# The stage of the ends folded into the edge stage, in a fused window-attention and graph-expert kernel

### Which function is being tuned?

```python
x = x + conv_ref(_ln_c(x), ...)                      # two window attentions, the second shifted
t = _to_tokens(x); x_flat = _ln_t(t)
h = (x_flat @ W_gat).reshape(M, HEADS, NUM_EXPERTS)  # 4 heads x 4
src = concatenate([edge_index[0], arange(M)]); dst = concatenate([edge_index[1], arange(M)])
e = leaky_relu((h * att_src).sum(-1)[src] + (h * att_dst).sum(-1)[dst], 0.2)
ee = exp(e - segment_max(e, dst)[dst])
alpha = ee / (segment_sum(ee, dst)[dst] + 1e-16)
agg = segment_sum(h[src] * alpha[:, :, None], dst) + b_gat
scores = _layernorm(agg, ln_gamma, ln_beta).reshape(M, HEADS, NUM_EXPERTS).mean(1)
topk_s, topk_i = top_k(scores, 2); w = softmax(topk_s)
out = sum over experts ei: where(topk_i == ei, w, 0).sum(-1) * (gelu(x @ W1[ei] + b1[ei]) @ W2[ei] + b2[ei])
x = t + out
```

### Which lines change?

- In `edges` SyncE issues the loads of the keys, of the raw destinations and of the first tokens ahead of the four loads of the experts' weights; VectorE waits for the weights only at its first use of a bias.
- The constants of `ends` (9 in all now) are made by GpSimd at the start of `edges`, and the zero rows behind `state_rows` are stored then.
- The row numbers (`end_rows()`) are computed between the last chunk's expert outputs and its math; the carry (`carried()`) behind the last math. Both read the counts, the first starts and the last state where they are in SBUF. The banks of the experts and counts are used again.
- GpSimd gathers the rows to mend when all stores of states have landed.
- The table of rows stays in an SBUF tensor that `edges` and `combine` share. The block `ends`, four DRAM tensors, three stores, four loads and one further store and load of the table are gone.

```diff
         @block.sync
         def _(sp):
-            sp.dma_start(w1[:, :, :], W1.rearrange("e p f -> p e f")).then_inc(s_w, 16)
-            sp.dma_start(w2[:, :, :, :].rearrange("p e h d -> p (e h) d"), W2.rearrange("e (h p) d -> p (e h) d", p=P)).then_inc(s_w, 16)
...
             load_keys(0, 0)
             load_keys(1, 1)
             load_raw(0, 0)
             load_x(0, 0)
+            sp.dma_start(w1[:, :, :], W1.rearrange("e p f -> p e f")).then_inc(s_w, 16)
+            sp.dma_start(w2[:, :, :, :].rearrange("p e h d -> p (e h) d"), W2.rearrange("e (h p) d -> p (e h) d", p=P)).then_inc(s_w, 16)
...
+            sp.wait_ge(s_c, CONSTANTS)
             sp.dma_start(state_rows[SORTED:SORTED + P, :], zero[:, 0:NROW]).then_inc(s_z, 16)
-            sp.wait_ge(s_step, mark["ends"])
-            sp.dma_start(end_rows, endi[:, :]).then_inc(s_out, 16)
-            sp.wait_ge(s_out, 16)
+            chunks(sp, body)
+            sp.wait_ge(s_z, 16)
             sp.wait_ge(s_new, 16)
...
-            sp.dma_start(last_state, O[1][:, TC, :]).then_inc(s_end, 16)
-            sp.dma_start(first_start, fmin[:, :]).then_inc(s_end, 16)
-            sp.wait_ge(s_hs, CHUNKS)
-            sp.dma_start(hist_out, hist[:, :]).then_inc(s_end, 16)
-            sp.wait_ge(s_end, 48)
...
         @block.vector
...
-            dve.wait_ge(s_c, 2)
-            dve.wait_ge(s_w, 64)
+            dve.wait_ge(s_c, CONSTANTS)
...
             def outputs(b, i):
                 c = 2 * i + b
+                if first_of(b, i):
+                    dve.wait_ge(s_w, 64)
...
                 outputs(b, i)
+                if last_of(b, i):
+                    end_rows()
                 st.k = 0
                 math(b, i, at + C)
                 assert st.k == M
+                if last_of(b, i):
+                    carried(O[b])
...
         @block.gpsimd
...
             chunks(pool, body)
+
+            pool.wait_ge(s_end, mark["row"])
+            for b in range(2):
+                pool.wait_ge(s_st[b], 16 * CHUNKS // 2)
             pool.wait_ge(s_z, 16)
             pool.indirect_dma_start(old[:, :], None, state_rows, bass.IndirectOffsetOnAxis(ap=ri[:, 0:1], axis=0)).then_inc(s_old, 16)
-            pool.wait_ge(s_step, mark["new"])
+            pool.wait_ge(s_end, mark["new"])
             pool.indirect_dma_start(state_rows, bass.IndirectOffsetOnAxis(ap=ri[:, 0:1], axis=0), new[:, :], None).then_inc(s_new, 16)
...
         @block.tensor
...
             chunks(pe, body)
+
+            pe.wait_ge(s_hs, CHUNKS)
+            pe.wait_ge(s_c, CONSTANTS)
+            pe.matmul(hbank[0][:, 0:HI], tri[:, :], hist[:, :], start=True, stop=True)
+            pe.matmul(hbank[1][:, 0:HI], ones[:, :], hist[:, :], start=True, stop=True).then_inc(s_pe, 1)
...
 def combine(...)
-            sp.dma_start(ix[:, :], end_rows).then_inc(s_ix, 16)
...
-            pool.wait_ge(s_ix, 16)
```

More of the change, by code:

```diff
@@ L1142, with edges @@
 RING = 8
-def edges(nc, sorted_keys, node_rows, edge_index, tnT, W1, b1, W2, b2, state_rows, expert_out, last_state, first_start, hist_out):
+CONSTANTS = 9
+EH = GDIM // GHEADS
+VCH = NROW - LCH
+def edges(nc, sorted_keys, node_rows, edge_index, tnT, W1, b1, W2, b2, state_rows, expert_out, endi):
     with ExitStack() as ctx:
@@ L1196, in edges @@
         yo = [sb(f"yo{b}", [P, UTILES, EXPERTS * P]) for b in range(2)]
+        tri = sb("tri", [P, P])
+        ones = sb("ones", [P, P])
+        ident = sb("ident", [P, P])
+        rowi = sb("rowi", [P, HI], I32)
+        rowf = sb("rowf", [P, HI])
+        pref = sb("pref", [P, HI])
+        tot = sb("tot", [P, HI])
+        zero = sb("zero", [P, HI])
+        nost = sb("nost", [P, 1])
+        x3 = sb("x3", [P, 3, VCH])
+        xe = sb("xe", [VCH, 3, P])
+        most = sb("most", [VCH, P + 1])
+        total = sb("total", [VCH, P + 1])
+        w2e = sb("w2e", [VCH, 2, P])
+        car = sb("car", [P, 2, VCH])
+        old = sb("old", [P, NROW])
+        new = sb("new", [P, NROW])
+        mm = sb("mm", [P, VCH])
+        mo = sb("mo", [P, VCH])
+        wc = sb("wc", [P, 2, VCH])
+        has = sb("has", [P, 1])
+        ri = sb("ri", [P, 2], I32)
+        rf = sb("rf", [P, 4])
         hbank = [ps("hbank0"), ps("hbank1")]
@@ L1223, in edges @@
         s_yst = [sem("s_yst0"), sem("s_yst1")]
+        s_passed = sem("s_passed")
         s_end = sem("s_end")
-        s_passed = sem("s_passed")
+        s_pe = sem("s_pe")
+        s_act = sem("s_act")
+        s_z = sem("s_z")
+        s_old = sem("s_old")
+        s_new = sem("s_new")
+        mark = {}
         keys_prev = sorted_keys[0:SORTED, :].rearrange("(p r) o -> p (r o)", p=P)
@@ L1248, in edges @@
         block = ctx.enter_context(nc.Block())
-        @block.sync
-        def _(sp):
-            sp.dma_start(w1[:, :, :], W1.rearrange("e p f -> p e f")).then_inc(s_w, 16)
-            sp.dma_start(w2[:, :, :, :].rearrange("p e h d -> p (e h) d"), W2.rearrange("e (h p) d -> p (e h) d", p=P)).then_inc(s_w, 16)
[L1254 to L1294, removed]
-            sp.dma_start(last_state, O[1][:, TC, :]).then_inc(s_end, 16)
-            sp.dma_start(first_start, fmin[:, :]).then_inc(s_end, 16)
-            sp.wait_ge(s_hs, CHUNKS)
-            sp.dma_start(hist_out, hist[:, :]).then_inc(s_end, 16)
-            sp.wait_ge(s_end, 48)
-            for b in range(2):
-                sp.wait_ge(s_st[b], 16 * CHUNKS // 2)
-                sp.wait_ge(s_yst[b], 16 * CHUNKS // 2)
@@ L1304, in _ @@
[L1304 to L1378, removed]
@@ L1501, in outputs, with step, end_rows @@
                     dve.tensor_tensor(yo[b][:, t, :], ybank[t % 2][:, :], b2r[:, :], ALU.add).then_inc(s_y, 1)
+            n = [0]
+            def step(ins, name=None):
+                ins.then_inc(s_end, 1)
+                n[0] += 1
+                dve.wait_ge(s_end, n[0])
+                if name is not None:
+                    mark[name] = n[0]
+            def end_rows():
+                step(dve.tensor_scalar(nost[:, :], fmin[:, :], 0.0, LOW, ALU.is_lt, ALU.mult))
+                step(dve.tensor_copy(x3[:, 2, :], nost[:, :].to_broadcast([P, VCH])))
+                dve.tensor_scalar(rf[:, 0:1], fmin[:, :], float(ROWS - 1), None, ALU.add)
+                step(dve.tensor_scalar(has[:, :], fmin[:, :], float(-ROWS), None, ALU.is_gt))
+                dve.tensor_copy(rf[:, 1:2], ri[:, 0:1])
+                step(dve.tensor_copy(rf[:, 2:3], ri[:, 1:2]))
+                step(dve.tensor_tensor(rf[:, 0:1], rf[:, 0:1], rf[:, 1:2], ALU.add))
+                step(dve.tensor_tensor(rf[:, 0:1], rf[:, 0:1], rf[:, 2:3], ALU.subtract))
+                step(dve.scalar_tensor_tensor(out=rf[:, 3:4], in0=rf[:, 0:1], scalar=has[:, 0:1], in1=rf[:, 2:3], op0=ALU.mult, op1=ALU.add))
+                step(dve.tensor_copy(ri[:, 0:1], rf[:, 3:4]), "row")
+                dve.wait_ge(s_pe, 1)
+                step(dve.tensor_copy(tot[:, :], hbank[1][:, 0:HI]))
+                step(dve.tensor_tensor_scan(pref[:, :], tot[:, :], zero[:, :], 0.0, ALU.add, ALU.add))
+                step(dve.tensor_tensor(pref[:, :], pref[:, :], tot[:, :], ALU.subtract))
+                step(dve.tensor_tensor(pref[:, :], hbank[0][:, 0:HI], pref[:, :], ALU.add))
+                step(dve.tensor_copy(rowf[:, :], rowi[:, :]))
+                step(dve.tensor_tensor(pref[:, :], pref[:, :], rowf[:, :], ALU.add))
+                step(dve.tensor_copy(endi[:, :], pref[:, :]), "ends")
@@ new lines, in carried @@
+            def carried(o):
+                dve.tensor_copy(x3[:, 0, 0:GHEADS], o[:, TC, MCH:LCH])
+                dve.tensor_copy(x3[:, 0, GHEADS:].rearrange("p (h e) -> p h e", e=EH), o[:, TC, MCH:LCH].unsqueeze(2).to_broadcast([P, GHEADS, EH]))
+                step(dve.tensor_copy(x3[:, 1, :], o[:, TC, LCH:]), "x3")
+                dve.wait_ge(s_pe, 2)
+                step(dve.tensor_copy(xe[:, :, :], cbank[0][0:VCH, 0:3 * P].rearrange("p (a b) -> p a b", a=3)))
+                dve.memset(most[:, 0:1], LOW)
+                step(dve.memset(total[:, 0:1], 0.0))
+                step(dve.tensor_tensor_scan(most[:, 1:], xe[:, 2, :], xe[:, 0, :], most[:, 0:1], ALU.add, ALU.max))
+                dve.tensor_tensor(w2e[:, 1, :], xe[:, 0, :], most[:, 1:], ALU.subtract)
+                step(dve.tensor_tensor(w2e[:, 0, :], most[:, 0:P], most[:, 1:], ALU.subtract))
+                step(dve.scalar_tensor_tensor(out=w2e[:, 0, :], in0=w2e[:, 0, :], scalar=0.0, in1=xe[:, 2, :], op0=ALU.min, op1=ALU.add), "w2")
+                dve.wait_ge(s_act, 1)
+                step(dve.tensor_tensor(xe[:, 1, :], xe[:, 1, :], w2e[:, 1, :], ALU.mult))
+                step(dve.tensor_tensor_scan(total[:, 1:], w2e[:, 0, :], xe[:, 1, :], total[:, 0:1], ALU.mult, ALU.add), "V")
+                dve.wait_ge(s_pe, 3)
+                step(dve.tensor_copy(car[:, :, :], cbank[1][:, 0:2 * VCH].rearrange("p (a b) -> p a b", a=2)))
+                dve.wait_ge(s_old, 16)
```

(160 more changed lines are left out.)

106 lines of the change are left out of this document (removed).

### Where does the old version spend its time?

One profiled execution on the slowest core, in us unless ns is written; L12 is line 12 of the kernel. 1 busy time (PEld: TensorE's weight loads), 2 busy tenths in 40 slices (PEclk: granted clock), 3 DMA queues, 4 the chain that ended last, 5 costly groups with the idle time before them and its releaser, 6 DMA issues. The chain is left out here.

```text
span 8314.6 us, 101072 instructions
## 1 busy us (share of the span) xinstructions
PE 4440.4 (53%) x29005; PEld 2290.4 (28%) x29005; DVE 5201.6 (63%) x15789; ACT 2132.3 (26%) x3826; POOL 4861.2 (58%) x5216
## 2 busy tenths in 40 slices
PE   5889888989834445344443535445353444535200
PEld 3555555555511212122121212212121121212100
DVE  9999888988945455454545545454554545445368
ACT  4666666666510101001010100101010010101034
POOL 2221111111167777777777777777777777777573
PEclk9999999999855656556565655656565565656555
DMA  1121111111111111111111111111111111111267
GB/s 47 45 54 49 48 48 49 49 49 47 54 40 43 32 43 32 32 43 32 43 32 43 32 32 43 32 43 32 37 37 32 43 32 42 32 35 39 79 194 254
DMA packets 537622, 419.47 MB, mean 50 GB/s; under 512 B 177554, under 2 KB 450498, under 8 KB 536642
## 3 DMA queue, kind: packets, MB, share of 16 engines
q1 hardware_dynamic: 323058, 323.88, 12.0%
q0 software_dynamic: 147552, 56.96, 7.0%
q10 hardware_dynamic: 66560, 33.56, 1.4%
HBM read 203.65 MB, written 176.72 MB: 46 GB/s over the span
## 5 line engine op out<-in xcount | busy, mean ns | idle before, releaser
L1321 POOL DMA_INDIRECT edge_G<-node_rows,edge_src x4352 | 4159.5, 956 | 1326.3 <-issue 1326.3
L1358 PE MATMUL edge_cbank<-edge_ohh,edge_ohl 128*128 128x256 bf16 x4096 | 1417.4, 395 | 2951.5 <-DVE edge_ohh L1491 2878.4
L1358 PEld LDWEIGHTS edge_cbank<-edge_ohh,edge_ohl 128*128 128x128 bf16 x4096 | 427.5, 104 | 3934.8 <-DVE edge_ohh L1491 3758.9
L1491 DVE TENSOR_SCALAR edge_ohh<-edge_iob,edge_dlf 128x256 bf16<-128x256 bf16 x4096 | 1193.6, 298 | 0.0
L561 POOL TENSOR_SCALAR attn_nw<-attn_mv 128x8 f32<-128x8 f32 x64 | 89.8, 1403 | 1814.4 <-DVE attn_mv L979 1814.3
L1490 DVE TENSOR_SCALAR edge_ohl<-edge_iob,edge_dlf 128x128 bf16<-128x128 bf16 x4096 | 1084.1, 265 | 14.8 <-DVE edge_dlf L1484 14.5
L1338 ACT ACTIVATE edge_hid<-edge_hbank,edge_b1c 128x512 f32<-128x512 f32 x512 | 351.6, 687 | 2498.2 <-PE edge_hbank L1365 2498.2
L1449 DVE COPY edge_O<-edge_O 128x24 f32<-128x24 f32 x64 | 12.4, 193 | 1533.2 <-DMA edge_G<-node_rows,edge_src 1533.2
L1501 DVE TENSOR_TENSOR edge_yo<-edge_ybank,edge_b2r 128x512 f32<-128x512 f32 x256 | 176.9, 691 | 946.9 <-PE edge_ybank L1374 946.9
L1341 ACT ACTIVATE edge_w<-edge_w 128x272 f32<-128x272 f32 x64 | 27.5, 429 | 2405.3 <-DVE edge_w L1463 2405.3
L859 PE MATMUL attn_score<-attn_km,attn_qT 128*64 128x512 f32 x2048 | 537.2, 639 | 176.0 <-DMA attn_km<-attn_kT 98.0
(11 more groups left out here) (239 smaller groups left out, 6424.5 us busy)
## 6 DMA issues: line engine op xcount, KB each, us to landing
edge_G<-node_rows,edge_src POOLq DMA_INDIRECT x4352, 2.4
expert_out<-edge_yo SPq DMA_DIRECT2D x64, 1024.0 KB
comb_ye<-expert_out SPq DMA_DIRECT2D x32, 2048.0 KB, 11.8
state_rows<-edge_O SPq DMA_DIRECT2D x64, 816.0 KB, 3.7
attn_km<-attn_kT SPq DMA_DIRECT2D x2048, 16.0 KB, 1.8
attn_xin<-in_x SPq DMA_DIRECT2D x32, 512.0 KB, 4.1
attn_xres<-in_x SPq DMA_DIRECT2D x32, 512.0 KB, 5.6
x_rows<-attn_x SPq DMA_DIRECT2D x32, 512.0 KB, 3.4
```

What stands on the lines that cost most here:

```text
L1321: pool.indirect_dma_start(G[b][:, t, :], None, node_rows, bass.IndirectOffsetOnAxis(ap=src[b][:, t:t + 1], axis=0)).then_inc(s_g[b][2 * t ...
L1358: pe.matmul(cbank[b][:, 0:HI], ohl[:, t % RING, :], ohh[:, t % RING, :], start=(t == 0), stop=(t == HC - 1)).then_inc(s_ohp, 1)
L1491: dve.tensor_scalar(ohh[:, t % RING, :], iob[:, :], dlf[:, 1, t:t + 1], None, ALU.is_equal).then_inc(s_oh, 1)
```

### What were the times without the change?

| what | value |
|---|---|
| median of three runs | 8315.46 us |
| the profiled execution, its own time | 8316.28 us |
| its span | 8314.6 us |
| PE / DVE / ACT / POOL busy | 53% / 63% / 26% / 58% |
| gathers of the edge stage (L1321) | 4352, 4159.5 us busy, 956 ns each, 1326.3 us idle before them, all of it "issue" |
| same, from issue to landing, median | 2.4 us |
| store of a chunk's states (L1289) | 816 KB, landing 3.7 us after issue (median) |
| last gather of the first batch of `combine` | issued by POOL at 7933.78 us, its data moves from 7935.03 for 2.46 us |
| DVE's wait before the last chunk's math (L1449) | 27.18 us |
| the chain that ended last | goes back from the end through `combine` (L1913, L1906, L1787) to its gathers (L1821) and to the load of the table of rows at 7853.81 us |

### Faster or slower?

About level: a run takes 0.25% less time than it did.

The changed kernel takes 8295.74 us (median of 9 runs, 8290.57 to 8302.67) against 8315.46 us (median of 9 runs, 8310.48 to 8325.83) for the kernel before: the ratio is 0.9975, with a 95% interval from 0.9965 to 0.9985. By the medians that is 19.7 us, 0.24%, faster.

A forecast was written before the change was run, and what follows sets the result against it. GpSimd's 4352 serial gathers were taken to bound the edge stage; 8315.5 us less 4.7 (earlier first gather) less 21.7 (shorter end) gave 8289 us, 0.32% faster, expected between 8279 and 8302, with 0.87 for faster by over 0.2%.

The forecast's parts named there:

- The two gains that it named: Edge stage: first gather 4.7 us earlier at its start, and 21.7 us less between last scan and last stage's first gather.
- a drift of the gathers' pace: Edge stage's gathers: smaller drifts of their pace make it a gain within 0.2%; chance of that outcome 0.10.
- a late expert store: End of edge stage: an expert store landing late holds the block, gain within 0.2%; chance of that outcome 0.10.
- GpSimd's gathers bound the edge stage: Edge stage: 4352 gathers issued one behind the other at about 1.25 us each; GpSimd's idle time is all "issue".
- Keys ahead of the weights: Start of edge stage: keys land at about 2310, after the constants; first gather at about 2313, not 2317.70: 4.7 us gained.
- Row numbers in VectorE's idle time: End of edge stage: the row table falls into VectorE's 27 us wait.
- the carry beside the gather of the old rows: Behind the last scan: the carry takes about 6 us beside the store's landing and old rows' gather, and is hidden.
- The way from the last scan to the last stage's first gather: End of edge stage: 34.7 us shrinks to about 13 us, so 21.7 us gained.
- the end of the block: Edge stage's exit: scatter takes 2.6 us to the block's end; with next block's step and expert store, about 13 us.
- The feared way to the other side: Edge stage: new SBUF and code placement slows each gather by 10 ns or more, costing 44 us, about 8333 us; slower 0.03.

### Why was the prediction nearly right, and where it missed?

The forecast was 8289 us; 8295.7 was measured, inside the range of 8279 to 8302, and faster as forecast. The two gains that it named are the ones that came, but the second was forecast at 21.7 us and gave 15.2. That the time stayed inside the range is in part luck: the range was wide enough for the missing 6.5 us, but it had been drawn for other causes, a drift of the gathers' pace or a late expert store, and neither came.

- *GpSimd's gathers bound the edge stage, so a first gather that comes earlier and a shorter way from the last scan to the last stage's first gather both move the end.* This held. The gathers kept their pace (954 ns each, 956 before), and from the first gather of the last stage to VectorE's first instruction on the gathered rows 81 us passed in every kernel traced.
- *Keys ahead of the weights: 4.7 us.* It gave 5.1: the first gather came 5.3 us after the stage's first transfer in place of 10.4. With the weights loaded first and waited for again, and the rest of the change kept, it was 10.45. The wait was another than forecast: the forecast had the keys arrive last and the constants end before, but VectorE waited for the last constant, 2.0 us into the stage, set up for 0.8 us and found the keys landed.
- *Row numbers in VectorE's idle time, the carry beside the gather of the old rows: both hidden.* This held; the carry was done 5.45 us behind the last scan, the old rows were there at 7.0.
- *The way from the last scan to the last stage's first gather shrinks from 34.7 to about 13 us.* This is the step that missed: it shrank to 19.5. Up to the start of the scatter the sum was nearly right (9.7 us forecast, 9.0 measured), by terms that were off to either side: the gather of the old rows was issued 4.4 us behind the scan (3.7 forecast for the store's landing) and the rows were there 2.6 us later (3.7 forecast; the two terms make 7.4, and 7.7 was used). What failed is the end of the block. It was put at 2.6 us behind the start of the scatter, the scatter's landing, as in the old block of the ends, in which only two indirect transfers were made. The exit of a block also waits for GpSimd's drain. Behind the edge stage's run of 4353 gathers, with the old rows' gather and the scatter after them, that drain ended 8.6 us after GpSimd had finished issuing the scatter, in place of the 1.3 us of the old block, and the first gather of the last stage came 10.5 us behind the start of the scatter, where the forecast had 3.3. Before, this long drain ran under the last chunk's math and cost nothing, and only the short one stood on the path, at the exit of the small block. The fold took the hidden place away and put the long drain on the path.

The main cause of the measured outcome is therefore this: 5.1 us from the earlier keys, and 15.2 us from a shorter end, which would have been 22.5 us without the long drain of GpSimd at the exit of the edge stage. Proof of the last part is that with one drain added in the 21 us in which GpSimd waits for the last states, the exit's drain fell to 1.3 us and the way from the last scan to the next gather to 12.25 us; with the exit's drain left out it was 12.4. The expert store is not the cause: with that store issued 44 us sooner the drain instruction of the exit took 9.83 us as before. In whole runs the gain of the early drain has the right sign: it took 8291.5 us, and the kernel with the expert store sooner, which keeps the long drain and ran beside it, 8302.8. Beside the changed kernel itself it was not timed; by the ratios to the kernel before, 0.9965 (0.9951 to 0.9979) with the early drain and 0.9975 and 0.9969 (0.9959 to 0.998) for the changed kernel on two other occasions, the intervals overlap and do not tell the two apart. The size, 7 us, is shown by the traces.

The feared way to the other side, a slower pace of every gather through the new placement in SBUF, did not come: 954 to 956 ns in every kernel traced.

What the drain works off stays open. The Trainium skill, "DMA: Bandwidth & Descriptors", section "SWDGE vs HWDGE vs iDMA", says that for a transfer issued by GpSimd its own cores compute the descriptors and append them to rings that the DMA engines empty. The traces agree that each gather occupies GpSimd, for 0.94 us and 0.30 us of issue; whether the rings are what the drain tidies up, no run here shows.

### What carries over to other kernels?

When two stages are fused, take the exit of each apart first: an engine that finished early in the old stage may have run its drain hidden, and after the fusion the same drain stands behind the last small piece of work. In this kernel it pays to drain GpSimd, after its long run of indirect transfers, where it waits anyway, before the short serial tail. And where the profile lays a wait at the end of a block to an engine that has long been idle, look at the queue instructions on that line for the one that ended last.

### What did the runs show of the hardware?

- GpSimd's drain at the exit of the edge stage ended 8.4 to 8.6 us after the last indirect transfer had been issued, with 4353, 4355 or 138 of them since the drain before it, though in the last two cases 21 us of idle time lay between the stage's own gathers and the last two transfers. It ended 1.3 us after the last one when only those two had gone.
- The number alone does not set it. At the exit of the last stage, behind 256 gathers, the drain ended 5.7 us after the last in the kernel before (8176.0 + 21.3 us, last gather issued by 8191.6), and 6.4 us in the kernel whose edge stage was left without a drain, where 4611 transfers had gone since the one before (8153.0 + 22.0 us, last gather issued by 8168.6). With no indirect transfer ahead of it, at the exit of the first stage, the drain took 0.4 us in all.
- Left out, the drain is owed to nobody that the trace shows: the next stage's 256 gathers took 1007 ns each, as in the changed kernel.
- In the middle of a run of gathers a drain stops GpSimd for 8.9 us.
